# Attention with monotonic distance decay: scale moved into the distance product, one logarithm per batch, minima by pieces, zeros by transfers

## The diff under test

- Layer norms: the reciprocal root of the variance is exp(-0.5 ln(var + eps)) on ScalarE; before it was an addition on VectorE, a root on ScalarE and a reciprocal on VectorE. The table of logarithm and exponential is loaded once at the start of the front stage.
- Zeros: GpSimd fills one tile at the start; five transfers copy zeros into the other tiles, in the queue of the input chunks; the pass of GpSimd over the distance table is gone.
- Attention: each block's scale is a scalar operand of the distance product, which becomes sixteen operations; the logarithm becomes one operation over the whole row and the root's exponential follows it directly. The second minima are taken of pieces of 16 columns, and a backward scan over 136 pieces joins them. All sixteen second exponentials are on ScalarE; before, VectorE subtracted in eight short blocks and ScalarE exponentiated those at the copy out of PSUM.
- TensorE's order in a step is changed, and the preparations at the start of attention move to GpSimd and ScalarE.
- Stages share semaphores (not shown).

```diff
-                        dve.wait_ge(has_std, turn + 1)
-                        st.link(v.reciprocal(rstd[:], std[:]))
-
+                        dve.wait_ge(has_std, 2 * turn + 2)
                         st.link(v.tensor_tensor(
-                            rstd[:].rearrange("p (b t) -> p b t", t=TT), rstd[:].rearrange("p (b t) -> p b t", t=TT),
+                            rstd[:].rearrange("p (b t) -> p b t", t=TT), std[:].rearrange("p (b t) -> p b t", t=TT),
...
                     @block.scalar
                     def _(act):
                         act.wait_ge(has_var, turn + 1)
-                        nc.scalar.activation(std[:], var[:], ACT.Sqrt).then_inc(has_std, 1)
+                        nc.scalar.activation(std[:], var[:], ACT.Ln).then_inc(has_std, 1)
+                        act.wait_ge(has_std, 2 * turn + 1)
+                        nc.scalar.activation(std[:], std[:], ACT.Exp, scale=-0.5).then_inc(has_std, 1)
...
-        def fill_tiles(pool):
+        zeroed = sem("tiles_zeroed")
+
+        def zero_tiles(pool):
             g = nc.gpsimd
-            g.memset(Vm[:], 0.0).then_inc(w_gpsimd, 1)
-            g.memset(Qd[:], 0.0).then_inc(w_gpsimd, 1)
-            g.memset(S2[:, 0:P * HALF], -NEG)
-            g.memset(S2[:, P * HALF:], 0.0)
-            g.memset(causal[:], 0.0)
-            pool.wait_ge(w_gpsimd, 1)
+            g.memset(S2[:], 0.0).then_inc(w_gpsimd, 1)
+            g.memset(causal[:], 0.0).then_inc(w_gpsimd, 1)
+
+        def zero_transfer(sp, n):
+            width = 2 * P * HALF
+            flat = Qd[:].rearrange("p u j h q -> p (u j h q)") if n < 2 else Vm[:].rearrange("p u c -> p (u c)")
+            at = width * (n % 2)
+            sp.wait_ge(w_gpsimd, 1)
+            sp.dma_start(flat[:, at:at + width], S2[:, P * HALF:]).then_inc(zeroed, 16)
+            if n == 3:
+                sp.dma_start(flat[:, 2 * width:], S2[:, P * HALF:P * HALF + 2 * (VM_COLS + P) - 2 * width]).then_inc(zeroed, 16)
+
+        def one_columns(pool):
+            g = nc.gpsimd
+            pool.wait_ge(zeroed, 80)
...
-                st.link(last)
-                nc.vector.tensor_scalar(norm["var"][:, u], norm["moments"][:, u, :, 1], norm["eps"], None,
-                                        ALU.add).then_inc(norm["has_var"].sem, 1)
+                last.then_inc(norm["has_var"].sem, 1)
 
             def norm_roots(act, norm, b, u):
                 act.wait_ge(norm["has_var"].sem, norm["has_var"].done(b))
-                nc.scalar.activation(norm["std"][:, u], norm["var"][:, u], ACT.Sqrt).then_inc(norm["has_std"].sem, 1)
+                nc.scalar.activation(norm["log"][:, u], norm["moments"][:, u, :, 1], ACT.Ln,
+                                     bias=norm["eps"]).then_inc(norm["has_rstd"].sem, 1)
+                act.wait_ge(norm["has_rstd"].sem, norm["has_rstd"].event(b, 0, 0))
+                nc.scalar.activation(norm["rstd"][:, u], norm["log"][:, u], ACT.Exp, scale=-0.5).then_inc(norm["has_rstd"].sem, 1)
 
             def norm_apply(dve, norm, b, u, rows, into, signal):
-                st = Steps(dve, norm["apply_steps"], 1 + norm["masked"], b)
-                dve.wait_ge(norm["has_std"].sem, norm["has_std"].done(b))
-                st.link(nc.vector.reciprocal(norm["rstd"][:, u], norm["std"][:, u]))
+                st = Steps(dve, norm["apply_steps"], 1, b)
+                dve.wait_ge(norm["has_rstd"].sem, norm["has_rstd"].done(b))
...
-                            sp.dma_start(chunks[:, u, :], x_chunks[:, bass.ds(2 * i + u, 1), :]
-                                         .rearrange("p b c -> p (b c)")).then_inc(x_landed[u], 16)
+                    open_signals(sp, list(at.values()) + [n["has_var"] for n in norms] + [n["has_rstd"] for n in norms])
+                    for b in range(B):
+                        after(sp, "tok", b, 2)
+                        sp.dma_start(chunks[:, b % 2, :], x_chunks[:, b, :]).then_inc(x_landed[b % 2], 16)
+                        if b % 2 and 0 < b // 2 <= 4:
+                            zero_transfer(sp, b // 2 - 1)
                     sp.dma_start(tables[:], packed_tables).then_inc(tables_landed, 16)
                     sp.dma_start(W[:, LATE:], weights[:, LATE:]).then_inc(loaded_late, 16)
-                    sp.wait_ge(w_gpsimd, 2)
+                    sp.wait_ge(zeroed, 80)
...
+                    a.preload_act_table_set("natural_log_exp_and_others")
+                    soft_logarithms(act)
                     pipeline(act, step, AHEAD, BEHIND)
-                    soft_logarithms(act)
...
+                    zero_tiles(pool)
...
                     pipeline(pool, step, AHEAD, BEHIND)
-                    fill_tiles(pool)
-                    pool.wait_ge(tables_landed, 16)
-                    g.tensor_scalar(tables[:, 0], tables[:, 0], 1e-10, None, ALU.max)
+                    one_columns(pool)
...
+                    dve.wait_ge(tables_landed, 16)
+                    v.tensor_scalar(restart[:], tables[:, 1, QB - 1::QB], -1.0, -1e38, ALU.add, ALU.mult)
+                    dve.wait_ge(w_gpsimd, 2)
+                    v.tensor_scalar(causal[:, 2 * P - QB:], w("last_key"), -1.0, None, ALU.mult)
                     soft_gammas(dve)
...
                         if there(-2):
-                            weighted_values(b - 2, u, range(0, H // 2))
-                        if there(1):
-                            scores(b + 1, 1 - u, range(2, NB))
+                            weighted_values(b - 2, u, range(0, 4))
+                        if there(1):
+                            scores(b + 1, 1 - u, range(2, 4))
                         if there(-2):
-                            weighted_values(b - 2, u, range(H // 2, H))
+                            weighted_values(b - 2, u, range(4, 6))
+                        if there(1):
+                            scores(b + 1, 1 - u, range(4, NB))
+                        if there(-2):
+                            weighted_values(b - 2, u, range(6, H))
                         if there(-1):
                             transposes(b - 1, 1 - u, (0, 1))
                         if there(-2):
                             projection(b - 2, u)
+                        if there(-1):
+                            transposes(b - 1, 1 - u, (2,))
                         if there(2):
                             scores(b + 2, u, range(0, 2))
-                        if there(-1):
-                            transposes(b - 1, 1 - u, (2,))
-                    pe.wait_ge(prepared, 3)
...
                     def roots(b, u):
                         act.wait_ge(y_ready1.sem, y_ready1.done(b))
-                        for j in SB_ORDER:
-                            k = SLOT[j]
-                            at = Y[:, u, OFF[j]:OFF[j] + SPAN[j]]
-                            last = a.activation(at, at, ACT.Ln, scale=scale[:, u, k:k + 1])
-                        last.then_inc(log_ready.sem, 1)
-
-                    def effects(b, u):
+                        a.activation(Y[:, u], Y[:, u], ACT.Ln, bias=small_eps[:, 2:3]).then_inc(log_ready.sem, 1)
                         act.wait_ge(log_ready.sem, log_ready.done(b))
                         a.activation(Y[:, u], Y[:, u], ACT.Exp, scale=0.5).then_inc(root_ready.sem, 1)
+
+                    def effects(b, u):
                         act.wait_ge(root_ready.sem, root_ready.done(b))
                         for part in PARTS:
...
-                        for j in range(HALF, NQ):
+                        for j in range(NQ):
+                            at = OFF[j] // QB
                             last = a.activation(S2[:, WIDE_OFF[j]:WIDE_OFF[j] + SPAN[j]], Z[:, OFF[j]:OFF[j] + SPAN[j]],
-                                                ACT.Exp, bias=top2[:, u, j:j + 1], scale=-1.0)
+                                                ACT.Exp, bias=top2[:, at:at + 1], scale=-1.0)
+                            if j == HALF - 1:
+                                last.then_inc(s2_short.sem, 1)
                         last.then_inc(s2_ready.sem, 1)
...
-                                ACT.Copy if c else ACT.Exp, scale=1.0 if c else -1.0).then_inc(p_ready.sem, 1)
+                                ACT.Copy).then_inc(p_ready.sem, 1)
...
-                    act.wait_ge(prepared, 3)
-                    a.preload_act_table_set("natural_log_exp_and_others")
+                    act.wait_ge(prepared, 2)
+                    a.activation(out_wb[0:D], w("out_w"), ACT.Copy)
+                    a.activation(out_wb[D:D + 1], w("out_b")[D:D + 1], ACT.Copy).then_inc(prepared, 1)
                     pipeline(act, step, AHEAD, BEHIND)
+
+                @block.gpsimd
+                def _(pool):
+                    g = nc.gpsimd
+                    g.memset(out_wb[:], 0.0)
+                    g.memset(oT[:], 0.0)
+                    g.memset(Ex[:, :, PACKED:], 0.0).then_inc(prepared, 1)
+                    pool.wait_ge(prepared, 1)
```

(80 more changed lines are left out.)

30 lines of the change are left out of this document (8 added, 22 removed).

## The computation

```python
def _L0_tok_ref(x, W, b, gamma, beta):          # B, S, F = 16, 2048, 16; 255 patches of 16 steps
    y = jnp.einsum('bpi,di->bpd', patches, W) + b
    mu = jnp.mean(y, axis=-1, keepdims=True)
    var = jnp.mean(jnp.square(y - mu), axis=-1, keepdims=True)
    return (y - mu) * jax.lax.rsqrt(var + EPS) * gamma + beta
...
# attention: D = 64, 8 heads of 8, causal convolution of 5 taps ahead of it
hid = _layernorm(low + sqrt_beta ** 2 * high + x, ln_w, ln_b)
scores = jnp.einsum('bhqd,bhkd->bhqk', q, k) / jnp.sqrt(jnp.float32(dk))
p_ = jax.nn.softmax(jnp.where(mask, scores, -1e+32), axis=-1) * mask
distcum = jnp.cumsum(p_, axis=-1)
disttotal = p_.sum(-1, keepdims=True)
dist = jnp.sqrt(jnp.clip((disttotal - distcum) * pos, 0.0))        # pos = |query - key|
gamma = -jax.nn.softplus(gammas)[None]
total_effect = jnp.clip(jnp.exp(dist * gamma), 1e-05, 100000.0)
scores = jnp.where(mask, scores * total_effect, -1e+32)
p = jax.nn.softmax(scores, axis=-1)
p = p.at[:, :, 0, :].set(0.0)
out = jnp.einsum('bhqk,bhkd->bhqd', p, v)
```

## Baseline

| | before |
|---|---|
| time, median of 3 (lowest to highest) | 1107.15 us (1101.98 to 1111.5) |
| profiled execution: its time, its span | 1097.57 us, 1095.7 us |
| busy over the span: PE, DVE, ACT, POOL | 814.7, 837.9, 576.9, 123.4 us |
| 55 to 110 us (front): PE, DVE, ACT busy | 44.2, 44.1, 17.7 us of 55 |
| 110 to 125 us: PE, DVE, ACT, POOL busy | 1.0, 14.9, 0.75, 14.95 us of 15 |
| 160 to 400 us (attention): PE, DVE, ACT busy | 166.2, 204.2, 211.7 us of 240 |
| DVE idle before the scan L849, all 16 batches | 24.3 us, released by ACT's exponentials L755 |
| ACT idle before the copies L795, all 16 batches | 26.8 us, 26.4 of it released by PE's transposes L698 |

### One profiled run, no edit

The page is one execution under the profiler, slowest core; times in us unless marked ns, Lnnn a source line. Parts: engine busy times, 40 slices in busy tenths (PEclk is TensorE's granted clock), DMA queues, the critical chain, the costliest instruction groups (busy, mean ns, idle before and its releaser), DMA issues. The chain is left out here.

```text
span 1095.7 us, 19327 instructions
## 1 busy us (share of the span) xinstructions
PE 814.7 (74%) x5708; PEld 662.6 (60%) x5734; DVE 837.9 (76%) x2874; ACT 576.9 (53%) x1244; POOL 123.4 (11%) x94
## 2 busy tenths in 40 slices
PE   7787454677767777667447988898676868589987
PEld 5676334566766666656425777777455656366765
DVE  5778857998888888884347888888378888577775
ACT  1333147998999899995302333333133333256653
POOL 1111500000000000000001111121044444000000
PEclk8979585888888888886758999999798889689888
DMA  2004000000000000000000000000000000000000
GB/s 59 20 19 156 5 5 6 6 8 5 5 7 7 5 5 6 6 3 3 0 1 1 1 0 0 0 0 1 1 1 0 0 0 2 0 2 0 0 0 39
DMA packets 53612, 10.57 MB, mean 10 GB/s; under 512 B 51009, under 2 KB 53057, under 8 KB 53185
## 3 DMA queue, kind: packets, MB, share of 16 engines
q1 hardware_dynamic: 53568, 10.04, 4.6%
HBM read 6.89 MB, written 1.05 MB: 7 GB/s over the span
## 5 line engine op out<-in xcount | busy, mean ns | idle before, releaser
L686 PE MATMUL psum<-QK,Qd 128*128 (+12 forms) x512 | 108.1, 371 | 32.8 <-DVE top L840 27.2
L686 PEld LDWEIGHTS psum<-QK,Qd 128*128 128x128 f32 x512 | 98.5, 242 | 44.6 <-DVE top L840 28.4
L698 PE MATMUL psum<-W,S 128*128 128x128 f32 x384 | 65.4, 326 | 62.0 <-ACT S L786 54.9
L714 PE MATMUL psum<-PT,Vm 128*128 128x128 f32 (+1 forms) x512 | 94.9, 341 | 18.5 <-ACT PT L795 13.8
L1166 POOL TENSOR_TENSOR Wn<-Wn,winv 128x1024 f32<-128x1024 f32 x16 | 32.0, 2000 | 606.1 <-DVE winv L1204 606.1
L698 PEld LDWEIGHTS psum<-W,S 128*128 128x128 f32 x384 | 55.9, 174 | 68.1 <-ACT S L786 58.8
L714 PEld LDWEIGHTS psum<-PT,Vm 128*128 128x128 f32 x512 | 78.0, 198 | 28.2 <-issue 14.3
L849 DVE TENSOR_TENSOR_SCAN Ex<-tables_sb,Ex 128x2176 f32<-128x2176 f32 x16 | 75.1, 4692 | 24.3 <-ACT Ex L755 24.2
L765 ACT ACTIVATE Ex<-Ex,scale 128x256 f32<-128x256 f32 (+15 forms) x256 | 78.1, 397 | 11.3 <-DVE Ex L859 11.3
L840 DVE CUSTOM_DVE_ANT_0 S<-psum,causal 128x256 f32<-128x256 f32 (+15 forms) x256 | 61.3, 296 | 29.1 <-PE psum L686 21.8
L219 PE MATMUL psum<-fill_x,fill_w 128*128 128x512 bf16 x190 | 73.0, 455 | 12.1 <-SPq L336 9.7
(11 more groups left out here) (303 smaller groups left out, 1920.1 us busy)
## 6 DMA issues: line engine op xcount, KB each, us to landing
tables_sb<-tables SPq DMA_DIRECT2D x1, 2176.0 KB, 8.2
chunks<-x_chunks SPq DMA_DIRECT2D x16, 128.5 KB, 2.1
Qd<-QK SPq DMA_DIRECT2D x128, 8.0 KB
W<-weights SPq DMA_DIRECT2D x1, 1842.0 KB, 12.3
Vm<-V SPq DMA_DIRECT2D x32, 32.0 KB, 2.3
out<-h_all SPq DMA_DIRECT2D x1, 1024.0 KB, 3.8
W<-weights SPq DMA_DIRECT2D x1, 655.5 KB, 4.1
```

Of the source, the lines that this page charges most:

```text
L686: last = t_.matmul(psum[:, (u * NB + n) % 2, at:at + SPAN[j]], Qd[:, u, j].rearrange("p h q -> p (h q)"), QK[:, bass.ds(b * ROWS, SPAN[j]) ...
L698: last = t_.transpose(psum[:, 2 + 2 * ((3 * u + c) % 2) + n // 4, (n % 4) * P:(n % 4 + 1) * P], S2[:, at:at + P], ident)
L714: last = t_.matmul(psum[:, 6 + u, kb * P:ROWS], vm[kb], mine, start=(h == 0 and kb == 0), stop=(h == H - 1 and kb == 0), skip_group_check= ...
```

## Measured

Run time went down by 3.4%.

| | before | after |
|---|---|---|
| time, median (lowest to highest) | 1105.37 us (1101.98 to 1111.5), 4 runs | 1067.62 us (1067.37 to 1070.6), 4 runs |
| ratio after to before | | 0.966, 95% interval 0.961 to 0.971 |
| span of the profiled execution | 1095.7 us | 1065.8 us |
| first scan of attention starts at | 157.4 us | 115.9 us |
| last addition of attention starts at | 536.3 us | 505.9 us |

A forecast was written before the change was run, and what follows sets the result against it. It took VectorE's standstill beside GpSimd's fills, and ScalarE and VectorE both near nine tenths busy in attention, as the bounds. Gains of 15 + 12 + 27 = 54 us gave 1053 us, range 1032 to 1078 us.

The forecast's parts named there:

- The fills, 15 us: End of the front stage: GpSimd's fills and table pass leave the gap where VectorE stands still, about 15 us gained.
- The layer norms, 12 us: Front stage: three variance additions and three reciprocals a batch leave VectorE for ScalarE, up to 1 us a batch, 12 us.
- ScalarE's side of attention: Attention: sixteen logarithms of 4.9 us a batch become one pass of 2.0 us; eight short exponentials add about 2.0 us.
- TensorE's earlier third transposes: Attention: TensorE's third set of transposes moves up, taking about 1 us of ScalarE's wait of 1.7 us a batch.
- The step that failed: Attention: VectorE's work about even, part of its waits given up; a batch from 22.9 to about 21.2 us, 27 us.
- The other side: Pieces over 0.35 us make VectorE pace attention, zero transfers delay input chunks: about 1120 us; slower by over 1%: chance 0.02.

## Afterwards

### Why the prediction was right in its range and wrong in its parts

Forecast were 1053 us, from 54 us gained: 15 at the fills, 12 in the layer norms of the front stage, 27 in attention. Measured were 1067.6 us and 37.8 us gained. The main cause of the measured gain is the work ahead of attention: the first scan of attention starts 41.5 us earlier, and with attention's loop of before put back in the changed kernel it took 1058.5 us, 49 us less than before. Attention gave nothing: from its first scan to its last addition it took 390.0 us, against 378.9 in the kernel before and 384.8 with the old loop put back. That the time still lay in the stated range is partly luck: two errors of opposite sign, some 14 us too little forecast ahead of attention and some 38 too much in it, partly cancelled. The traces place 30 of the 37.8 us, since the profiled execution of before was 7.8 us quicker than its median; where the rest lies is open.

- **The fills, 15 us: right.** With GpSimd's fills and its table pass put back, the kernel took 1082.8 us, 15.1 us more than changed. VectorE's small operations stood still again, for 10.1 and 5.7 us beside GpSimd's. By the Trainium skill ("SBUF — State Buffer", SBUF: two separate sides) the port pair that VectorE and GpSimd share is held exclusively for a whole instruction, and the other engine fully blocks. The trace fits that, and shows more: one VectorE operation waited through several memsets of GpSimd in a row, 10 us, not only one.
- **The layer norms, 12 us: under-sized.** A pair of batches in the front stage went from 14.2 to 11.3 us, 1.4 us a batch, and the sixteenth batch's token moments came 16.2 us earlier. The six small operations that left took up about 1.15 us a batch from start to next start (reciprocals 0.20 us each, additions 0.08, 0.22 and 0.25 us); the other 0.3 us, in waits, I have not traced, and no run has the layer norms alone. Not in the sum at all were the table loads and the preparations between the front stage and attention: that stretch fell from 15.4 to 9.1 us, 6.2 us. With the fills, 16.2 + 6.2 + 15.1 = 37.5 us of the 41.5 are placed; the rest lies in the last turns of the front stage.
- **ScalarE's side of attention: right as work, wrong as worth.** Sixteen logarithms of 4.9 us a batch became one of 2.1, and the eight short exponentials that came on cost 2.0, as forecast. ScalarE's busy time fell by 5.7 us in twelve batches (fourth scan to sixteenth). But relieving it further in the changed kernel, by 2.1 us a batch, changed nothing (1068.9 us), and its wait for VectorE grew from 10.5 to 27.6 us in 180 us. TensorE's earlier third transposes were to take about 1 us of ScalarE's wait a batch; that wait fell by 0.6 us, from 14.0 / 8 to 9.1 / 8. The same new order made TensorE's scores late for VectorE, which was not in the sum: with TensorE's old order put back VectorE waited 0.8 us a batch for scores and not 1.8. On balance the order still pays, as the kernel with the old one took 4.7 us more.
- **The step that failed: a batch of attention 1.7 us shorter, 27 us over sixteen, because VectorE's work "comes out about even and gives up part of its waits".** The work did come out nearly even, 2.9 us more in twelve batches, but the waits stayed: 3.2 us a batch before, (265.6 - 227.0) / 12, and 3.1 after, (266.6 - 229.9) / 12. A batch took 22.1 us before and 22.2 after. (The forecast's 22.9 us for before is too high by 0.8: it comes out as 160 us over seven batches, where the starts of the scans give 22.1.) VectorE's wait for exponentials did fall, from 1.5 to 0.85 us a batch, and its wait for scores rose as much, from 1.0 to 1.8. The 1.4 us of short shifts that left had been done between the masking and the scan, where VectorE waits for the last exponentials anyway; 0.85 us of that place is now an idle wait.
- **What the same work can take.** With one logarithm in the old loop the busy times of VectorE and ScalarE over twelve batches were 227.1 and 210.2 us and a batch took 20.4 us; in the changed loop, relieved of the root, they were 229.9 and 210.8 us and a batch took 22.2 us. That is nearly the same work, 1.8 us apart, of which 1.5 us are waits of VectorE, (266.1 - 229.9 - 245.0 + 227.1) / 12: about half of them for the last exponentials, where the short shifts used to stand, and half for scores, which TensorE's new order brings later. This is a comparison of waits in two traces; the two kernels also differ in TensorE's granted clock, 0.92 against 0.81, and neither the clock nor the two places were tried one at a time.
- **The other side came half true.** The forecast named a way to a longer time: pieces of over 0.35 us, VectorE setting attention's pace, and zero transfers holding up the input chunks. The pieces took 0.28 us each, where 0.24 was in the sum, and the chunks landed as before (2.2 us, 2.1 before); yet VectorE does stand ahead of ScalarE in the changed loop. The distance product back in one piece gave 17.2 us of the kernel, so the sixteen pieces are the dearest item of the change. Only 0.6 us a batch of it came in the steady part, where VectorE's waits for TensorE grew in place of the work: behind VectorE, TensorE stands next.
- **What the ends cost was not in the sum.** While the loop fills and drains, less work of other engines hides a longer operation. The start (first scan to fourth) grew by 5.5 us, and with the product in one piece it was as before. The end (last scan to last addition) grew by 4.6 us, of which 1.7 went with the product in one piece; ScalarE's second exponentials of 4.9 us in place of 2.9 stand there three times in a chain with TensorE's products. That they are the rest is read from the timeline alone.

The Trainium skill's "Perfetto Trace Analysis", Identifying the Most-Contended Engine, says to find the bottleneck by occupancy. Here that would name ScalarE after the change, 236.1 us busy of 266.6 against VectorE's 229.9. But 25.4 us less work on ScalarE moved the twelve batches by 0.5 us, and 22.4 us less on VectorE by 7.3 us; the measurement decides.

### What to carry to other kernels

In a loop that hands a batch from engine to engine, price moved work by where it stands. Ahead of a wait that would be there anyway it is nearly free, so taking it out of such a gap gains little, as with the short shifts here. On the chain that sets the pace it counts until the next engine's chain takes over: the product pieces cost their full 1.9 us a batch while the loop filled, and 0.6 us in the steady part. When two engines are both near nine tenths busy, relieving one brings about the wait that the other has for it: 2.1 us a batch in the old loop, where VectorE waited 1.9 us for exponentials, and nothing in the changed loop, where VectorE's wait of 0.85 us hung on its own masking. What has been added to the other comes off that. Where VectorE's small operations stand still beside fills of GpSimd, move the fills elsewhere (15 us here), and count the loop's first and last turns by themselves.

### What the runs showed of the hardware that I had not expected

- A VectorE operation of 64 columns did not get in between memsets of GpSimd that follow one another. In the run with the fills back it took 10.0 us (0.31 us elsewhere) and ended with the last memset, through memsets of 3.73, 3.51, 2.66, 0.31 and, four together, 0.41 us; before, it was 10.0 us as well, through 3.72, 3.51, 0.95, 1.80, 0.31 and 0.41 us.
- The operation right behind it shows a span of 9.6 us as well, beginning inside the span of the blocked one: an operation of 128 x 2 elements that takes 0.16 us elsewhere. Such rows are two operations in one stall and are not to be added.
- Sixteen VectorE products of 136 columns on average, each with a scalar from memory, took 4.41 us together, 0.28 us each from start to next start; one product over all 2176 columns, with a constant for the scalar, took 2.41 us.
- Zero transfers of 1 MB from tile to tile took 5.0 and 4.6 us in the queue of the input chunks, and the chunks' median to landing stayed at 2.2 us (2.1 before).
- Taking 25 us of busy time from ScalarE in twelve batches moved the twelve batches by 0.5 us.
